# All gather matrices before the long sort, sorts one class at a time, the seven-slot class summed by TensorE

### What is the reference?

```python
h = jnp.maximum(_layernorm(x), 0.0)
adj_d = _dilate_adj(adj, mask)          # drops every skip-th neighbour of nodes with more than 10
valid = adj_d > 0
sv = jnp.sort(jnp.where(valid[..., None], h[:, None], big), axis=2)
for tau, wt in zip([0.25, 0.5, 0.75], [0.25, 0.5, 0.25]):
    pos = clip(tau * (m - 1), 0)        # m valid neighbours; linear interpolation
    agg += wt * (sv[lo] * (1 - frac) + sv[hi] * frac)
hid = relu((h + agg) @ W1 + b1)
return x + (hid @ W2 + b2) * mask
```

### What does the change do?

On VectorE, the gather matrices of groups 5, 6 and 7 are all made before the 14-slot sort (class 0), none between the layers of a sort; the four unplace matrices of VectorE move ahead of the first sort; classes 2 and 1 are sorted one after the other. Class 1 leaves `SUMMED_BY_POOL`, so ScalarE makes seven weight matrices for it and TensorE sums it. ScalarE makes its first two unplace matrices later. On TensorE and ScalarE, the tail is ordered class by class. The gather matrices that ScalarE makes stay the same three of group 1 (the code for them is made general).

```diff
-    SUMMED_BY_POOL = [3, 4, 1]
+    SUMMED_BY_POOL = [3, 4]
...
             def unplace_tile(r):
 
+                if r == UNPLACE_BY_VECTOR[0]:
+                    dve.wait_ge(top_moved, 2)
+                    dve.wait_ge(rows_out, EARLY_ROWS + T // ROWS)
...
             gather_hot_through(EARLY - 1)
             mark_present()
             count_present()
+            for r in UNPLACE_BY_VECTOR:
+                unplace_tile(r)
             sort_together([(3, 0)], {0: [quantile_places], 1: [rank_distances]})
             gather_hot_through(2)
             rank_weights()
-            sort_together([(4, 0)], {turn: [next_gather_hot, next_gather_hot] for turn in range(3)})
-            gather_hot_through(4)
+            sort_together([(4, 0)])
+            gather_hot_through(5)
             read_flags()
-            sort_together([(0, 0)], {1: [decide], **{turn: [next_gather_hot] for turn in range(2, 10)}})
             gather_hot_through(VECTOR_HOT_GROUPS[-1])
-            for r in UNPLACE_BY_VECTOR:
-                unplace_tile(r)
-            sort_together([(2, 0), (1, 0)])
+            sort_together([(0, 0)], {1: [decide]})
+            sort_together([(2, 0)])
+            sort_together([(1, 0)])
             sort_together([(5, 0)])
             finish()
             with dve.If(general_taken(dve) > 0):
...
-            unplace_tiles(0)
             act.wait_ge(kept_ready, 1)
             take_gathered(0)
             late = EARLY_ROWS + T // ROWS
...
             rows(late + 5, len(ROW_BANKS))
             act.wait_ge(weights_ready, 1)
             take_gathered(2)
+            unplace_tiles(0)
             take_gathered(3)
             weight_matrices(0)
             take_gathered(4)
-            unplace_tiles(2)
             act.wait_ge(weights_in, 64)
             sums_of(3)
+            unplace_tiles(2)
+            sums_of(4)
             take_gathered(5)
             weight_matrices(2)
-            sums_of(4)
             take_gathered(6)
             hidden_of(3)
             hidden_of(4)
+            weight_matrices(1)
             take_gathered(7)
             weight_matrices(5)
-            take_part(3, 0)
-            take_part(4, 0)
-            sums_of(0)
-            take_part(3, 1)
-            take_part(4, 1)
-            hidden_of(0)
-            take_part(3, 2)
-            take_part(4, 2)
-            sums_of(2)
-            take_part(0, 0)
-            take_part(0, 1)
-            hidden_of(2)
-            take_part(0, 2)
+            for q in range(3):
+                take_part(3, q)
+                take_part(4, q)
+            for k in (0, 2):
+                sums_of(k)
+                hidden_of(k)
+                for q in range(3):
+                    take_part(k, q)
             sums_of(1)
-            take_part(2, 0)
-            take_part(2, 1)
             hidden_of(1)
-            take_part(2, 2)
+            take_part(1, 0)
             sums_of(5)
-            take_part(1, 0)
+            take_part(1, 1)
             hidden_of(5)
-            take_part(1, 1)
-            take_part(5, 0)
             take_part(1, 2)
-            take_part(5, 1)
-            take_part(5, 2)
+            for q in range(3):
+                take_part(5, q)
             with act.If(general_taken(act) > 0):
                 act.wait_ge(all_stored, 1)
                 act.wait_ge(g_hT_ready, 1)
...
             gather(7)
             last_layer(3)
             last_layer(4)
-            sum_class(0)
-            subtract_part(3, 0)
-            subtract_part(4, 0)
-            hidden_layer(0)
-            subtract_part(3, 1)
-            subtract_part(4, 1)
-            sum_class(2)
-            last_layer(0)
+            for q in range(2):
+                subtract_part(3, q)
+                subtract_part(4, q)
             unplace_class(3)
             unplace_class(4)
-            subtract_part(0, 0)
-            hidden_layer(2)
-            subtract_part(0, 1)
+            for k in (0, 2):
+                sum_class(k)
+                hidden_layer(k)
+                last_layer(k)
+                for q in range(2):
+                    subtract_part(k, q)
+                unplace_class(k)
             sum_class(1)
-            last_layer(2)
-            unplace_class(0)
-            subtract_part(2, 0)
             hidden_layer(1)
-            subtract_part(2, 1)
+            last_layer(1)
+            subtract_part(1, 0)
             sum_class(5)
-            last_layer(1)
+            subtract_part(1, 1)
             hidden_layer(5)
-            unplace_class(2)
-            subtract_part(1, 0)
+            unplace_class(1)
             last_layer(5)
-            subtract_part(1, 1)
-            unplace_class(1)
-            subtract_part(5, 0)
-            subtract_part(5, 1)
+            for q in range(2):
+                subtract_part(5, q)
             unplace_class(5)
             with pe.If(general_taken(pe) > 0):
                 pe.wait_ge(all_stored, 1)
```

More of the change, by code:

```diff
@@ L130, in quantile_gnn @@
     assert NPE == sum(nt * slots for _, nt, slots in CLASSES)
-    SCALAR_HOT_GROUP, VECTOR_HOTS = 1, 5
+    SCALAR_HOTS = {1: 3}
     ROWS = 4
@@ L182, in quantile_gnn @@
         off_place = sb("off_place", [P, N], FP16)
-        off_key = sb("off_key", [P, T - VECTOR_HOTS, group_cols[SCALAR_HOT_GROUP][1] * P], FP16)
+        off_key = sb("off_key", [P, 3 * HOT_COLS * P], FP16)
         gather_hot = sb("gather_hot", [P, 2 * T * HOT_COLS * P], FP16)
@@ L457, in quantile_gnn @@
         VECTOR_HOT_GROUPS = list(range(len(GROUPS)))
+        scalar_hots_before = {g: sum(n for h, n in SCALAR_HOTS.items() if h < g) for g in SCALAR_HOTS}
         hots_through, at = {}, 0
         for g in VECTOR_HOT_GROUPS:
-            at += VECTOR_HOTS if g == SCALAR_HOT_GROUP else T
+            at += T - SCALAR_HOTS.get(g, 0)
             hots_through[g] = at
@@ L1184, in take_own, with scalar_gather_hot @@
                 last.then_inc(own_wired, 1)
-            def scalar_gather_hot():
-                a, n = group_cols[SCALAR_HOT_GROUP]
+            def scalar_gather_hot(g):
+                a, n = group_cols[g]
                 keys = key_row[:, a:a + n, :].rearrange("p n m -> p (n m)")
-                act.wait_ge(rows_out, rows_through[SCALAR_HOT_GROUP])
-                for i, t in enumerate(range(VECTOR_HOTS, T)):
-                    act.activation(off_key[:, i, :], keys, ACT.Abs, bias=node_key[:, t:t + 1],
-                                   scale=-1.0).then_inc(off_ready, 1)
[L1194 to L1199, removed]
+                act.wait_ge(rows_out, rows_through[g])
+                if g >= HOT_BUFFERS:
+                    act.wait_ge(gathered_sum, g - HOT_BUFFERS + 1)
+                done = 1 + scalar_hots_before[g]
+                act.wait_ge(scalar_hot_ready, done)
+                ts = range(T - SCALAR_HOTS[g], T)
+                for i, t in enumerate(ts):
+                    act.activation(off_key[:, i * n * P:(i + 1) * n * P], keys, ACT.Abs, bias=node_key[:, t:t + 1],
+                                   scale=-1.0).then_inc(off_ready, 1)
+                for i, t in enumerate(ts):
+                    act.wait_ge(off_ready, done + i + 1)
+                    act.activation(hot_buffers[g % HOT_BUFFERS][:, t, 0:n * P], off_key[:, i * n * P:(i + 1) * n * P],
+                                   ACT.Relu, bias=ones_f[:, 0:1], scale=-1.0).then_inc(scalar_hot_ready, 1)
+            scalar_gather_hot(1)
             take_own(0)
@@ L1431, in gather @@
                 for t in range(T):
-                    if g == SCALAR_HOT_GROUP and t >= VECTOR_HOTS:
-                        pe.wait_ge(scalar_hot_ready, 1 + t - VECTOR_HOTS + 1)
+                    if t >= T - SCALAR_HOTS.get(g, 0):
+                        pe.wait_ge(scalar_hot_ready, 1 + scalar_hots_before[g] + t - (T - SCALAR_HOTS[g]) + 1)
                     else:
```

### Where does the old version spend its time?

One profiled execution on the slowest core, in us unless ns is written; L12 is line 12 of the kernel. 1 busy time (PEld: TensorE's weight loads), 2 busy tenths in 40 slices (PEclk: granted clock), 3 DMA queues, 4 the chain that ended last, 5 costly groups with the idle time before them and its releaser, 6 DMA issues.

```text
span 113.6 us, 4115 instructions; the slowest of 8 cores (111.6 to 113.6 us)
## 1 busy us (share of the span) xinstructions
PE 85.3 (75%) x1731; PEld 70.2 (62%) x1731; DVE 75.0 (66%) x288; ACT 57.8 (51%) x141; POOL 25.8 (23%) x87
## 2 busy tenths in 40 slices
PE   0001956968999979899999955578999999998600
PEld 0000321545558979899999945458988899677500
DVE  1591297799078997699999749999989940000200
ACT  5044588307169999998313979005745122443100
POOL 7992980700000000004792000000000083000000
PEclk9999996799599999999999996555999999999985
DMA  2969996000000000000000000000000000000030
GB/s 79 197 163 320 330 356 245 1 0 0 6 0 0 6 6 9 0 6 0 9 6 6 0 6 0 0 0 6 0 6 0 0 6 0 0 6 0 0 96 13
DMA packets 2269, 5.34 MB, mean 47 GB/s; under 512 B 648, under 2 KB 968, under 8 KB 2248
## 3 DMA queue, kind: packets, MB, share of 16 engines
q1 hardware_dynamic: 2248, 5.05, 14.8%
HBM read 4.52 MB, written 0.52 MB: 44 GB/s over the span
## 4 chain that ended last, share of the span: by engine, by line
PE 50%; DVE 14%; ACT 14%; DMA 11%; SPq 3%; issue 3%
PE ps L1439 19%; DMA adj_in_sb<-in_adj 11%; PE ps L1531 5%; PE ps L1468 5%; PE ps L1361 4%; DVE arena L932 4%; DVE arena L939 3%; PE ps L1499 3%; PE ps L1479 2%; ACT off_key L1192 2%; PE ps L1421 2%; SPq L490 2%; ACT arena L1211 2%; DVE gather_hot L776 2%; PE ps L1375 2%
## 5 line engine op out<-in xcount | busy, mean ns | idle before, releaser
L1439 PE MATMUL ps<-h_parts,gather_hot 128*128 128x64 bf16 x480 | 18.0, 201 | 5.0 <-DVE gather_hot L776 4.9
L1439 PEld LDWEIGHTS ps<-h_parts,gather_hot 128*128 128x128 f16 x480 | 16.5, 103 | 6.3 <-DVE gather_hot L776 4.6
L630 POOL TENSOR_TENSOR weighed<-arena,wgt 128x64 f32<-128x64 f32 (+1 forms) x15 | 5.7, 411 | 61.5 <-DVE arena L939 31.3
L1439 PE MATMUL ps<-h_parts,adj_in_sb 128*128 128x64 bf16 x552 | 17.9, 195 | 0.0
L1439 PEld LDWEIGHTS ps<-h_parts,adj_in_sb 128*128 128x128 f16 x552 | 17.4, 100 | 0.3 <-issue 0.3
L932 DVE TENSOR_TENSOR arena<-arena 128x256 f32<-128x256 f32 (+5 forms) x45 | 14.1, 334 | 2.1 <-ACT arena L1211 1.5
L939 DVE TENSOR_TENSOR arena<-arena 128x256 f32<-128x256 f32 (+5 forms) x42 | 13.8, 343 | 0.0
L1135 ACT ACTIVATE signs<-adj_in_sb,below 128x1024 f16<-128x1024 f32 x8 | 9.2, 1148 | 8.5 <-DMA adj_in_sb<-in_adj 8.4
L776 DVE TENSOR_SCALAR gather_hot<-key_row,node_key 128x512 f16<-128x512 f16 (+1 forms) x29 | 10.6, 406 | 3.1 <-ACT key_row L1160 3.1
L1336 PE MATMUL ps<-key_rows,ones_h 2*128 2x512 f16 x4 | 1.9, 483 | 13.2 <-ACT signs L1135 13.2
L776 DVE TENSOR_SCALAR adj_in_sb<-key_row,node_key 128x896 f16<-128x896 f16 (+1 forms) x32 | 11.5, 423 | 0.0
(11 more groups left out here) (197 smaller groups left out, 157.5 us busy)
## 6 DMA issues: line engine op xcount, KB each, us to landing
adj_in_sb<-in_adj SPq DMA_DIRECT2D x8, 512.0 KB, 11.2
x_sb<-in_x SPq DMA_DIRECT2D x1, 256.0 KB, 3.2
table<-h_sb SPq DMA_DIRECT2D x1, 256.0 KB, 7.8
out<-yb SPq DMA_DIRECT2D x2, 128.0 KB, 2.9
w1s<-in_L_gnn_W SPq DMA_DIRECT2D x1, 32.0 KB
w2s<-in_L_gnn_W SPq DMA_DIRECT2D x1, 32.0 KB
mask<-in_nodemask SPq DMA_DIRECT2D x1, 1.0 KB, 6.5
b_rows<-in_L_gnn_b SPq DMA_DIRECT2D x1, 0.8 KB
```

The source lines that it names most:

```text
L630: pool.tensor_tensor(weighed[:, i, 0:nt, :], G[:, where[i], :, :], wgt[:, r0:r0 + nt, i:i + 1].to_broadcast([P, nt, C]), ALU.mult).then_in ...
L1439: last = nc.tensor.matmul(gathered_ps[bank_of[g]][:, j, :], hot[:, t, j * P:(j + 1) * P], h_parts[:, t, part, :], start=(t, j, part) == (0 ...
```

### How fast was the old version?

| what | value |
|---|---|
| time, median of 3 | 115.56 us (115.42 to 115.72) |
| the profiled execution's own time | 115.33 us |
| its span, slowest core (all: 111.6 to 113.6) | 113.6 us |
| TensorE busy | 85.3 us (75%) |
| VectorE busy | 75.0 us (66%) |
| ScalarE busy | 57.8 us (51%) |
| GpSimd busy | 25.8 us (23%) |
| chain that ended last | TensorE 50%, VectorE 14%, ScalarE 14%, DMA 11% |

### What happened to the run time?

New time over old: 1.0573, so slower.

The changed kernel takes 122.33 us (median of 4 runs, 121.77 to 122.62) against 115.64 us before: a ratio of 1.0573, 95% interval 1.0527 to 1.0619. It is 6.7 us slower; I had forecast 1.9 us slower.

What follows compares the result with a forecast made beforehand. TensorE was taken to set the end: sum of class 0 from 84 us plus a 25.8 us chain gives 109.8 us, 2.2 us later, less about 0.3 us: 1.9 us slower, 117.5 us, range 115.0 to 119.6 us.

Steps and rivals of the forecast that it cites:

- Gathers earlier: TensorE, gathers before the tail: gather(5) to gather(7) run back to back, so TensorE leaves them near 78 us instead of 86.
- 0.3 us that I counted as gained near 46 us: Gain of about 0.3 us near 46 us, taken off the 2.2 us by which the tail was to end later.
- VectorE no limit: VectorE, 14-slot sort: its total hardly moves, the sort ends near 80.6 us and is not the limit.
- Start of the tail: ScalarE's y parts start near 80.5 us; TensorE's sum of class 0 begins near 84 us, 3.4 us earlier than before.
- Length of the serial chain: Tail, class by class: 6.9 us, 8.7 us and 10.2 us, together 25.8 us, against 20.2 us before.
- The sum of class 1 on TensorE: Tail on TensorE: new sum of class 1, counted at 1.9 us instead of 0.4 us, within the 10.2 us of classes 1 and 5.
- The way to the other side: Tail: class 0's sum begins near 81 us, chain takes 24.3 us, kernel 113.2 us; chance of faster 0.15.

### Why the forecast had the right side and less than a third of the size

**The main cause.** The changed order of the tail (the sums, layers and unplacing behind the gathers), one class at a time, makes the kernel slower. TensorE and ScalarE hand each class to and fro in short steps, and no other class's work fills the gaps. With only that order put back to the interleaved one, in which the steps of several classes take turns, and the rest of the change kept, the kernel took 111.69 us, 4.8% less than the kernel before (ratio 0.9524, 0.9441 to 0.9607). With only that order put into the kernel before, it took 131.22 us (ratio 1.1208). More than half of what the order costs in the changed kernel comes through TensorE's clock: with its gaps filled by unused matmuls it took 116.21 us instead of 122.33 us.

**Gathers earlier: right, and by more than forecast.** I said that with every gather matrix made before the 14-slot sort TensorE would leave the gathers near 78 us instead of 86; it left them at 75.65 us. The 5.75 us that I took for 168 matmuls came from a stretch that began when the clock was still low; at full clock they took 5.06 us. A further 0.3 us that I counted as gained near 46 us did not appear on core 7: there TensorE began the matmuls with the kept keys that follow at 47.69 us, and at 47.14 us before the change.

**VectorE no limit: right.** I placed the end of its 14-slot sort near 80.6 us; it came near 79.7 us, and the sum that needs it began at 82.68 us on the slowest core.

**Start of the tail: near, by two errors that partly cancel.** I placed the first y parts (the first bf16 part of y on ScalarE) at 80.5 us and the sum of class 0 near 84 us. The parts began at 77.65 us, 2.9 us earlier, but the unplacing of classes 3 and 4 took 3.63 us, because the clock had already fallen (0.79 from 78 to 86 us); on core 0 it took 2.26 us. The sum began at 82.68 us, 1.3 us earlier than I had placed it: 3.7 us earlier than on the same core before (86.36), 4.7 us earlier than on the core that was slowest before (87.41), where I had said 3.4 us.

**Length of the serial chain: the step that failed.** I added the durations of the old chain, all at full clock, and got 25.8 us from the sum of class 0 to the last unplacing. The slowest core needed 32.5 us. With the gaps filled it needed 26.7 us, so the list of steps and waits was nearly complete, and the durations were what was wrong:

| from the start of the sum | forecast | changed kernel | gaps filled |
|---|---|---|---|
| class 0 | 6.9 us | 7.7 us | 7.2 us |
| class 2 | 8.7 us | 10.4 us | 8.8 us |
| classes 1 and 5 | 10.2 us | 14.3 us | 10.7 us |
| together | 25.8 us | 32.5 us | 26.7 us |

The forecast put a fall of the clock in the emptier tail at nothing: it is neither in the sum nor named. It cost 5.8 us on the slowest core. The kernel before held a warning: from 68 to 78 us TensorE waited over and over for a gather matrix, and its granted clock was 0.55 there; I took this as a cost that goes away, and did not ask where the change makes the same pattern anew. The Trainium skill, "TensorE: Matmul & The Clock Gate", section "What's actually happening", says that "the default state is throttled, and activity releases the throttle"; the runs agree, as unused matmuls in the gaps brought the granted clock from 0.61 to 1.00 in the last stretch (100 to 115.2 us, and 100 to 110 us with the gaps filled).

**The sum of class 1 on TensorE: mis-sized.** I counted 1.9 us instead of 0.4 us, a cost of 1.5 us; with the gaps filled, at full clock, it did take 1.9 us. In the changed kernel's chain it was 2.77 us against 0.63 us with GpSimd, 2.1 us at reduced clock; the kernel with this class back on GpSimd was 1.6 us faster (120.77 us).

**The way to the other side: not taken by this kernel.** I said that it could come out faster if the sum of class 0 began as the sort ends, near 81 us, and the chain took 24.3 us. Neither held: the sort ended near 79.7 us, the sum began 3 us later, and the chain took 32.5 us. It is the changed kernel with the interleaved tail put back that comes near this: there the rank matmuls of class 0 began at 79.88 us and the last unplacing ended near 103.8 us, 24.0 us later, 2.8 us of which is again a half-speed sum after a wait of 2.19 us.

**One core near the forecast: by luck.** Core 0 of the changed kernel has a span 2.4 us over its own before (114.3 against 111.9 us), close to the 1.9 us that I had forecast for the whole. The steps do not match: its sum of class 0 began at 79.57 us instead of 84 us, and its tail took 29.5 us instead of 25.8 us, as it too lost clock on the way (24 unplace matmuls in 1.44 us at 85.87 us).

**How the 6.7 us add up.** The part of the change ahead of the tail, with class 1 on TensorE, gains about 4 us under the interleaved order (115.64 to 111.69 us; against the 116.11 us timed beside it, 4.4 us, and by the ratio 5.5 us). The serial order then costs 4.5 us at full clock, in waits and the fillers in them (111.69 to 116.21 us), and 6.1 us through the clock (116.21 to 122.33 us). The split goes by kernels timed in different batches of runs (the kernel before took 115.64 and 116.11 us in them), so each term is good to about half a microsecond. Two things blur it further. The fillers take some time where they are longer than the gap. The interleaved tail has a half-speed sum of its own (5.38 us instead of 2.63 us on its slowest core), so that against an interleaved tail at full clock the waits would cost more than 4.5 us. Nor is the price of the order a constant: in the kernel before it cost 15.1 us (116.11 to 131.22 us), in the changed kernel 10.6 us. On a core of the kernel before with the serial tail, 2.9 us of it was that the sum of class 0 now came after the unplacing of classes 3 and 4.

### What carries over to other kernels?

When an order becomes more serial, sum the new chain twice, once with durations at full clock and once at the reduced clock that the trace shows where TensorE waited between short bursts, and let the second sum into the forecast. Split a change by stages before you judge it: here two of its parts pulled against each other, and the kernel with the serial tail left out was 10.6 us faster than the whole. Which piece of the rest brings its gain (the gather matrices made before the long sort, the unplace matrices moved, the sorts separated) was not tested one by one; the sum of class 1 on TensorE is not among the gains, as moving it back to GpSimd in the changed kernel gained 1.6 us. Unused matmuls in the waits are a cheap experiment that separates time lost to the clock from time lost in the waits themselves.

### What did the runs show of the hardware that was not expected?

- TensorE's granted clock fell without any long pause. On the slowest core of the changed kernel TensorE waited for ScalarE 19 times between 76 and 115 us, 8.2 us in all, and no single wait was longer than 0.8 us. Yet the granted clock was 0.74 from 86 to 92.5 us (busy 4.98 of 6.5 us) and 0.61 from 100 to 115.2 us. The matmuls then took up to 1.7 times as long (24 in 1.44 us against 0.86 us).
- The fall differed between cores of one execution that run the same program: 0.61 on core 7 (100 to 115.2 us) and 1.00 on core 0 (100 to 108 us), with spans of 120.8 and 114.3 us. On all cores but core 0 the last 24 unplace matmuls took 1.45 us, on core 0 0.86 us. With the interleaved tail put back, the same sum after the same wait of about 2.2 us took 5.38 us on one core and 2.83 us on two others. The slowest core sets the time, so the kernel pays for the unluckiest one.
- Adding 73 matmuls to the busiest engine made the kernel 6.1 us faster.
